# Layer 0's attention weights divided by their sums on POOL, batch by batch, and the engines' orders searched anew

## What was changed

Each batch's exponentials are scaled in place on POOL by the reciprocals of their sums, after the exponentials and before the transposes; sums0 and spread0 go, and heads0 multiplies with the bare mask. All four orders are new.

```diff
-                step(nc.gpsimd.memset(spread, 0.0))
-                nc.gpsimd.affine_select(out=spread.rearrange("r b (g m) -> r b g m", g=G), ...
...
+            def normalise0(b):
+                pool.wait_ge(s_rinv, b + 1)
+                for g in range(G):
+                    t, k = big[:, (b % 2) * G + g, 0:S], tile0(b, g)
+                    nc.gpsimd.tensor_scalar(t, t, rinv[:, k:k + 1], 1.0, ALU.mult, ALU.mult).then_inc(p_ready, 1)
...
-            def sums0(t):
-                wait_copied(dve, ("scores0", BT * t + BT - 1, G - 1))
-                nc.vector.reciprocal(rinv[:, 16 * t:16 * t + 16], rsum[:, 16 * t:16 * t + 16]).then_inc(s_rinv, 1)
-            def spread0(t):
-                key = ("spread0", t)
-                wait_filled(dve, key)
-                copied(nc.vector.tensor_tensor(rmask, bank(key).rearrange("p (b j q) -> p b j q", b=BT, j=HG),
-                                               broadcast(broadcast(mask4[:], 1, BT), 3, Q), ALU.mult), key)
-                wait_copied(dve, key)
+            def norm0(b):
+                k = tile0(b, 0)
+                wait_copied(dve, ("scores0", b, G - 1))
+                nc.vector.reciprocal(rinv[:, k:k + G], rsum[:, k:k + G]).then_inc(s_rinv, 1)
...
                 step(nc.vector.tensor_tensor(own.rearrange("p (b q j) -> p b j q", b=BT, j=HG),
-                                             acc.rearrange("p (b j q) -> p b j q", b=BT, j=HG), rmask, ALU.mult))
+                                             acc.rearrange("p (b j q) -> p b j q", b=BT, j=HG),
+                                             broadcast(broadcast(mask4[:], 1, BT), 3, Q), ALU.mult))
...
-            def sums0(t):
-                key = ("sums0", t)
-                pe.wait_ge(s_rinv, t + 1)
-                wait_bank_free(pe, key)
-                filled(tr(bank(key)[0:16, 0:P], rinv[:, 16 * t:16 * t + 16]), key)
-            def spread0(t):
-                key = ("spread0", t)
-                wait_copied(pe, ("sums0", t))
-                pe.wait_ge(consts_ready, 1)
-                wait_bank_free(pe, key)
-                for b in range(BT):
-                    ins = mm(bank(key)[:, P * b:P * b + P], spread[:, b, :], rT)
-                filled(ins, key)
             def p0T(b, c):
                 key = ("p0T", b, c)
                 if c == 0:
-                    wait_copied(pe, ("scores0", b, G - 1))
+                    pe.wait_ge(p_ready, G * (b + 1))
```

Of the orders, POOL's up to layer 0's experts (the other three are reshuffled in the same way, with norm0 on VectorE behind each batch's scores):

```diff
-start cnorm.0.0 cnorm.0.1 cnorm.0.2 consts cnorm.1.0 cnorm.1.1 cnorm.1.2 cnorm.2.0 cnorm.2.1 bias mask.0 cnorm.2.2
-cnorm.3.0 cnorm.3.1 cnorm.3.2 cnorm.4.0 cnorm.4.1 mask.1 cnorm.4.2 mask.2 cnorm.5.0 ln.1.0 mask.3 drms.0 cnorm.5.1
-cnorm.5.2 ln.2.0 cnorm.6.0 hid0.0.0
+start consts cnorm.0.0 cnorm.0.1 norm0.0 norm0.1 cnorm.0.2 cnorm.1.0 cnorm.1.1 mask.0 cnorm.1.2 norm0.2 norm0.3
+mask.1 mask.2 cnorm.2.0 norm0.4 bias cnorm.2.1 cnorm.2.2 ln.1.0 norm0.5 cnorm.3.0 cnorm.3.1 cnorm.3.2 cnorm.4.0
+norm0.6 cnorm.4.1 cnorm.4.2 mask.3 norm0.7 drms.0 cnorm.5.0 ln.2.0 hid0.0.0
```

More of the change, by code:

```diff
@@ L43 @@
 PE_ORDER = """
[L44 to L73, removed]
@@ L74 @@
-hid1.0.7 y1.0.5 linout.1 y1.0.6 y1.0.7 xT.6.1 b1.0 hid1.1.0 hid1.1.1 hid1.1.2 gate1.1 y1.1.0 hid1.1.3 y1.1.1
-hid1.1.4 y1.1.2 hid1.1.5 y1.1.3 hid1.1.6 y1.1.4 y1.1.5 hid1.1.7 y1.1.6 cwT1.1 y1.1.7 b1.1
+start prep.0.0 prep.0.1 prep.0.2 prep.1.0 scores0.0.0 scores0.0.1 scores0.0.2 bcast.0 scores0.0.3 prep.1.1 prep.1.2
+prep.2.0 scores0.1.0 scores0.1.1 scores0.1.2 prep.2.1 prep.2.2 scores0.1.3 p0T.0.0 weight.w13T.0 prep.3.0 av0.0.0
+p0T.0.1 weight.w13T.1 p0T.0.2 weight.w2T.0 weight.w13T.2 prep.3.1 p0T.0.3 weight.w2T.1 prep.3.2 p0T.1.0
@@ new lines @@
+weight.w13T.3 av0.0.1 p0T.1.1 rows prep.4.0 weight.w13T.4 p0T.1.2 weight.w13T.5 weight.w13T.6 weight.w13T.7
+weight.wkT.0 av0.0.2 av0.0.3 av0.1.0 av0.1.1 av0.1.2 prep.4.1 weight.w13T.8 prep.4.2 prep.5.0 p0T.1.3 scores0.2.0
+scores0.2.1 scores0.2.2 scores0.2.3 scores0.3.0 scores0.3.1 prep.5.1 prep.5.2 scores0.3.2 bcast.1 scores0.3.3
+av0.1.3 p0T.2.0 weight.m12.0 p0T.2.1 weight.wkT.1 av0.2.0 p0T.2.2 weight.w11T.0 weight.w11T.1 p0T.2.3 av0.2.1
+av0.2.2 av0.2.3 p0T.3.0 prep.6.0 p0T.3.1 scores0.4.0 scores0.4.1 scores0.4.2 scores0.4.3 scores0.5.0 av0.3.0
@@ new lines @@
+prep.6.1 weight.w11T.2 p0T.3.2 p0T.3.3 av0.3.1 scores0.5.1 scores0.5.2 scores0.5.3 lam_rows av0.3.2 av0.3.3
+weight.w11T.3 p0T.4.0 weight.w2T.2 p0T.4.1 out0.0 p0T.4.2 p0T.4.3 prep.6.2 scores0.6.0 av0.4.0 av0.4.1 xT.1.0
+prep.7.0 av0.4.2 scores0.6.1 scores0.6.2 scores0.6.3 dproj.0 p0T.5.0 dval.0 dscore.0 prep.7.1 weight.w11T.4 p0T.5.1
+weight.w11T.5 p0T.5.2 prep.7.2 weight.w11T.6 p0T.5.3 av0.4.3 p0T.6.0 av0.5.0 scores0.7.0 scores0.7.1 scores0.7.2
+scores0.7.3 av0.5.1 av0.5.2 weight.w11T.7 p0T.6.1 p0T.6.2 daT.0 weight.w12T.0 av0.5.3 dpv.0 av0.6.0 av0.6.1 av0.6.2
@@ new lines @@
+weight.w12T.1 weight.woT.0 p0T.6.3 weight.w12T.2 weight.w12T.3 av0.6.3 p0T.7.0 doT.0 p0T.7.1 weight.w12T.4 dout.0
+weight.w12T.5 p0T.7.2 weight.w12T.6 av0.7.0 p0T.7.3 xT.2.0 gate0.0 hid0.0.0 hid0.0.1 hid0.0.2 hid0.0.3 av0.7.1
+av0.7.2 av0.7.3 cwT0.0 y0.0.0 hid0.0.4 weight.w12T.7 hid0.0.5 y0.0.1 out0.1 hid0.0.6 xnT.0 hid0.0.7 y0.0.2 y0.0.3
+hid0.0.8 weight.g.0 y0.0.4 xT.1.1 dproj.1 y0.0.5 y0.0.6 dval.1 xnT.1 y0.0.7 y0.0.8 dscore.1 lat.0 q1.0.0 q1.0.1
+qkp.0.0 qkp.0.1 scores1.0.0 ownT.0 scores1.0.1 ownS.0 scores1.0.2 scores1.0.3 scores1.1.0 scores1.1.1 scores1.1.2
@@ new lines @@
+xnT.2 daT.1 xnT.3 scores1.1.3 p1T.0.4 dpv.1 scores1.2.0 scores1.2.1 p1T.0.0 p1T.0.1 p1T.0.2 p1T.0.3 av1.0.0 av1.0.1
+doT.1 av1.0.2 dout.1 p1T.1.4 av1.0.3 scores1.2.2 p1T.1.0 p1T.1.1 xT.2.1 scores1.2.3 p1T.1.2 hid0.1.0 gate0.1 av1.1.0
+scores1.3.0 hid0.1.1 p1T.1.3 scores1.3.1 scores1.3.2 hid0.1.2 xnT.4 hid0.1.3 cwT0.1 scores1.3.3 y0.1.0 av1.1.1
+hid0.1.4 hid0.1.5 y0.1.1 p1T.2.4 hid0.1.6 p1T.2.0 y0.1.2 y0.1.3 av1.1.2 hid0.1.7 av1.1.3 p1T.2.1 xnT.5 p1T.2.2
+p1T.2.3 p1T.3.4 y0.1.4 hid0.1.8 y0.1.5 av1.2.0 p1T.3.0 p1T.3.1 y0.1.6 av1.2.1 av1.2.2 p1T.3.2 y0.1.7 av1.2.3 p1T.3.3
@@ new lines @@
+y0.1.8 own.0 av1.3.0 av1.3.1 lat.1 av1.3.2 q1.1.0 q1.1.1 av1.3.3 qkp.1.0 qkp.1.1 oT1.0.0 ownT.1 oT1.0.1 ownS.1
+scores1.4.0 scores1.4.1 scores1.4.2 scores1.4.3 scores1.5.0 out1.0 scores1.5.1 scores1.5.2 xnT.6 scores1.5.3 p1T.4.4
+p1T.4.0 p1T.4.1 p1T.4.2 scores1.6.0 p1T.4.3 scores1.6.1 av1.4.0 xT.5.0 scores1.6.2 lin.0 p1T.5.4 av1.4.1 xnT.7
+p1T.5.0 av1.4.2 linout.0 scores1.6.3 scores1.7.0 p1T.5.1 p1T.5.2 xT.6.0 av1.4.3 p1T.5.3 hid1.0.0 scores1.7.1 gate1.0
+av1.5.0 scores1.7.2 av1.5.1 scores1.7.3 p1T.6.4 av1.5.2 p1T.6.0 p1T.6.1 p1T.6.2 av1.5.3 p1T.6.3 hid1.0.1 y1.0.0
@@ L76 @@
+p1T.7.4 av1.6.0 av1.6.1 own.1 av1.6.2 av1.6.3 y1.0.1 p1T.7.0 hid1.0.2 p1T.7.1 p1T.7.2 av1.7.0 p1T.7.3 av1.7.1
+av1.7.2 av1.7.3 y1.0.2 oT1.1.0 oT1.1.1 hid1.0.3 out1.1 hid1.0.4 y1.0.3 hid1.0.5 xT.5.1 y1.0.4 lin.1 hid1.0.6
+hid1.0.7 y1.0.5 linout.1 cwT1.0 y1.0.6 y1.0.7 xT.6.1 b1.0 hid1.1.0 gate1.1 hid1.1.1 hid1.1.2 hid1.1.3 y1.1.0 y1.1.1
+hid1.1.4 y1.1.2 hid1.1.5 y1.1.3 y1.1.4 hid1.1.6 y1.1.5 hid1.1.7 cwT1.1 y1.1.6 y1.1.7 b1.1
 """
 ACT_ORDER = """
-loads start prep.0.0 prep.0.1 prep.1.0 scores0.0.0 scores0.0.1 prep.0.2 prep.1.2 scores0.0.2 scores0.0.3 bcast.0
@@ L79 @@
[L79 to L97, removed]
+loads start prep.0.0 prep.0.1 prep.1.0 scores0.0.0 scores0.0.1 scores0.0.2 prep.1.1 scores0.0.3 prep.2.0 prep.1.2
@@ new lines @@
+scores0.1.0 scores0.1.1 prep.2.1 prep.2.2 scores0.1.2 p0T.0.0 scores0.1.3 weight.w13T.0 prep.3.0 p0T.0.2
+weight.w13T.1 p0T.0.1 weight.w13T.2 p0T.1.0 p0T.0.3 weight.w13T.3 rows weight.w13T.4 lam_dots p0T.1.2 weight.w13T.5
+prep.4.1 p0T.1.3 scores0.2.0 scores0.2.1 scores0.2.2 scores0.2.3 scores0.3.0 prep.5.1 scores0.3.1 scores0.3.2
+scores0.3.3 bcast.1 weight.w11T.0 weight.w11T.1 p0T.3.0 scores0.4.0 scores0.4.1 scores0.4.2 scores0.4.3 p0T.3.2
+scores0.5.0 p0T.3.3 scores0.5.1 scores0.5.2 weight.w11T.3 scores0.5.3 p0T.4.1 prep.6.2 scores0.6.0 xT.1.0 dproj.0
@@ new lines @@
+scores0.6.1 scores0.6.2 scores0.6.3 prep.7.1 weight.w11T.4 dsoft.0.0 p0T.5.1 prep.7.2 dsoft.0.1 weight.w11T.5
+p0T.5.2 weight.w11T.6 p0T.6.0 p0T.5.3 scores0.7.0 scores0.7.1 scores0.7.2 scores0.7.3 daT.0 p0T.6.1 weight.w11T.7
+dpv.0 weight.w12T.0 weight.w12T.2 weight.w12T.3 p0T.7.0 doT.0 weight.w12T.4 p0T.7.2 weight.w12T.6 xT.2.0 gate0.0
+hid0.0.0 hid0.0.1 hid0.0.2 act0.0.0 p0T.7.3 hid0.0.3 act0.0.1 act0.0.2 cwT0.0 hid0.0.4 act0.0.3 weight.w12T.7 xnT.0
+act0.0.4 hid0.0.5 hid0.0.6 hid0.0.7 act0.0.5 hid0.0.8 act0.0.6 xT.1.1 dproj.1 act0.0.7 act0.0.8 xnT.1 lat.0 q1.0.0
@@ new lines @@
+dsoft.1.0 dsoft.1.1 qk.0.0 qk.0.3 ownT.0 ownS.0 scores1.0.0 scores1.0.1 scores1.0.2 scores1.0.3 scores1.1.0
+scores1.1.1 xnT.2 scores1.1.2 dpv.1 xnT.3 p1T.0.0 scores1.1.3 p1T.0.3 doT.1 scores1.2.0 scores1.2.1 xT.2.1
+scores1.2.2 gate0.1 hid0.1.0 hid0.1.1 act0.1.0 p1T.1.3 scores1.2.3 scores1.3.0 hid0.1.2 cwT0.1 hid0.1.3 scores1.3.1
+scores1.3.2 act0.1.1 scores1.3.3 act0.1.2 hid0.1.4 act0.1.3 hid0.1.5 act0.1.4 hid0.1.6 act0.1.5 hid0.1.7 act0.1.6
```

(47 more changed lines are left out.)

36 lines of the change are left out of this document (18 added, 18 removed).

## What the kernel has to compute

```python
q = _split_heads(query @ Wq.T + bq, B, T)
k = _split_heads(key @ Wk.T + bk, B, key.shape[1])
v = _split_heads(value @ Wv.T + bv, B, value.shape[1])
scores = jnp.einsum('bhqd,bhkd->bhqk', q, k) / jnp.sqrt(jnp.float32(D_K)).astype(q.dtype)
weights = jax.nn.softmax(scores, axis=-1)
x = jnp.einsum('bhqk,bhkd->bhqd', weights, v)
...
return x @ Wo.T + bo
```

## The kernel as it stood

| | |
|---|---|
| time, median of 3 | 284.71 us (280.39 to 285.79) |
| the profiled execution's own time | 282.22 us |
| its span | 280.5 us |
| PE busy | 255.2 us (91%) |
| DVE busy | 215.9 us (77%) |
| ACT busy | 131.8 us (47%) |
| POOL busy | 100.9 us (36%) |

### One profiled run, no edit

The page is one execution under the profiler, slowest core; times in us unless marked ns, Lnnn a source line. Parts: engine busy times, 40 slices in busy tenths (PEclk is TensorE's granted clock), DMA queues, the critical chain, the costliest instruction groups (busy, mean ns, idle before and its releaser), DMA issues.

```text
span 280.5 us, 6000 instructions
## 1 busy us (share of the span) xinstructions
PE 255.2 (91%) x2051; PEld 188.9 (67%) x2051; DVE 215.9 (77%) x633; ACT 131.8 (47%) x344; POOL 100.9 (36%) x180
## 2 busy tenths in 40 slices
...
GB/s 169 350 322 65 317 249 76 2 2 39 0 115 89 65 40 0 4 0 13 26 2 2 1 1 2 0 2 22 19 0 0 1 2 1 2 1 0 12 2 9
DMA packets 16630, 14.20 MB, mean 51 GB/s; under 512 B 2422, under 2 KB 14168, under 8 KB 16472
## 3 DMA queue, kind: packets, MB, share of 16 engines
...
...
## 4 chain that ended last, share of the span: by engine, by line
PE 50%; DVE 24%; SPq 9%; issue 6%; POOL 4%; DMA 3%; ACT 3%; DVEq 0%; ACTq 0%; POOLq 0%
PE banks L1394 41%; SPq L484 9%; PE banks L1399 9%; DMA wraw<-in_L_ffn_w 3%; DVE nmax L1068 2%; DVE big L1086 2%; DVE x_sb L1297 1%; DVE pT L938 1%; DVE tmp L1308 1%; DVE hid L1366 1%; POOL small L578 1%; DVE sc L1244 1%; POOL big L659 1%; ACT big L776 1%; DVE small L1240 1%
## 5 line engine op out<-in xcount | busy, mean ns | idle before, releaser
L1399 PE MATMUL banks<-ident,big 128*128 128x128 f32 x256 | 36.1, 275 | 0.3
L1399 PEld LDWEIGHTS banks<-ident,big 128*128 128x128 f32 x256 | 29.7, 143 | 8.3 <-issue 6.8
L578 POOL TENSOR_TENSOR rstd<-rstd,minus_half 128x1 f32<-128x1 f32 (+2 forms) x19 | 14.4, 758 | 57.2 <-DVE rstd L952 47.5
L712 ACT ACTIVATE pT<-banks 128x512 f32<-128x512 f32 (+2 forms) x42 | 22.9, 548 | 19.0 <-PE banks L1399 11.4
L1394 PE MATMUL banks<-pT,ctx_sb 128*128 128x512 f32 x64 | 31.8, 593 | 0.0
L776 ACT ACTIVATE big<-big,nmax 128x544 f32<-128x544 f32 x32 | 23.8, 743 | 15.6 <-DVE nmax L1086 12.6
L776 ACT ACTIVATE big<-banks,nmax 128x512 f32<-128x512 f32 x32 | 21.6, 691 | 9.4 <-DVE nmax L1068 8.0
L1086 DVE CUSTOM_DVE_ANT_0 big<-banks,negmask,nlat 128x512 f32<-128x512 f32 x32 | 23.1, 744 | 3.2 <-PE banks L1394 2.5
L938 DVE COPY pT<-banks 128x512 f32<-128x512 f32 (+1 forms) x32 | 19.9, 633 | 6.6 <-PE banks L1399 6.5
L659 POOL TENSOR_SCALAR big<-big,rinv 128x512 f32<-128x512 f32 x32 | 21.7, 696 | 0.0
L1068 DVE TENSOR_REDUCE nmax<-banks 128x1 f32<-128x512 f32 x32 | 19.9, 681 | 1.3 <-PE banks L1394 1.2
...
## 6 DMA issues: line engine op xcount, KB each, us to landing
...
```

Of the source, the lines that this page charges most:

```text
L578: return nc.gpsimd.tensor_tensor(dst, src, minus_half[:, 0:src.shape[1]], ALU.pow)
L712: copied(nc.scalar.activation(dst, src, ACT.Copy), key)
L1399: return nc.tensor.transpose(dst, src, ident[0:k, 0:k])
```

## On the chip

Run time went up by 2.0%.

The kernel after takes 288.77 us (median of 10 runs, 286.51 to 293.12), the kernel before 284.14 us on the same chip; the ratio is 1.0204, 95% interval 1.0146 to 1.0261. It is slower by about 2% (1.5 to 2.6% by the interval), where 282 us had been forecast. The profiled execution of after took 291.62 us (span 289.4 us) at a mean granted clock of 0.965; undisturbed runs are some 3 us shorter, at 0.976 to 0.988, so its rows are read for mechanisms and the sizes come from the ratios.

What follows compares the result with a forecast made beforehand. TensorE was taken as the bound, except a chain at 80 to 95 us. TensorE work saved 2.8 us, the order perhaps 2, about 2 went back by drms.0: from 284.7 to 282 us, range 275.5 to 289.

Steps and rivals of the forecast that it cites:

- as throughput this costs little: POOL's 32 added scalings, 22.3 us in all, were said to fit, POOL being busy 1.72 of 15 us at 80 to 95 us.
- In the early batches weight transposes fill that time: Between each early batch's exponentials and transposes, about 3 us with scaling and reciprocal, TensorE would do weight transposes.
- The way to the slower side that the prediction named: 3 us unfilled for three later pairs of batches and drms.0 late: about 9 us, 293 us; slower by over 2% 0.17.
- Up to 2.8 us go onto that chain: In the last batch POOL scales ahead of drms.0, adding up to 2.8 us to the chain through layer 0's second attention.
- 2.8 us less TensorE work, of which I expect most to count: For two tiles TensorE loses a transpose of the reciprocals and four small matmuls each, 2.8 us in all, mostly saved time.
- The new order, perhaps 2 us in favour: The new order, its later stages shuffled without an evident loss, was put at perhaps 2 us gained.

Runs made afterwards that it cites:

- The old division in the new orders: The change's new orders with sums0 and spread0 put back to divide the product, scalings left out; 285.53 to 291.69 us, median 290.37, against 283.16 before.

## Looking back

### Why the prediction was wrong

The forecast was 282 us, about 1% faster; measured were 288.77 us, ratio 1.0204. The time lies inside the stated range, 275.5 to 289, but 0.23 us under its upper end, which speaks for the width of the range and not for the sum; the direction was wrong.

**Main cause.** The 32 scalings on POOL cost about 1.7 of the 2.04% by which the change is slower: with them left out and all else as in the change the kernel ran at 1.0035 (0.9983 to 1.0087) of the kernel before. They cost in two ways. As work: done on a spare buffer for which nobody waits, they still left the kernel at 1.017 (1.0099 to 1.0241). The same 614 instructions of VectorE were then busy 213.3 us, against 210.5 with the scalings left out and 214.7 in the change. The softmax of the first tile's second attention took 11.70 us, against 9.40 with the scalings left out and 9.26 in the kernel before; and TensorE waited 3.63 us to transpose its weights, against 1.31 with the scalings left out. As a wait: put into the old orders, where that softmax took 9.20 us and VectorE was busy 215.7 us in all (215.9 before), they made TensorE wait 8.3 us for POOL, and the kernel ran at 1.0341 (1.0264 to 1.0417).

**The step that failed: "as throughput this costs little".** POOL had the time for 22.3 us, and the size was right (22.7 us measured). But POOL's idle time from 80 to 95 us was not free: VectorE, which sets the pace there, was slowed by POOL's work beside it, for which the sum had no term. The prediction also took POOL's scalings as an addition to work that stays where it is; but POOL, busy 18.95 of 20 us from 30 to 50 us before, now stops there for each batch's reciprocals, and its context normalisation came to lie beside the softmax. The length of that softmax grows with POOL's busy time within it, over the kernels run ("moved": POOL does the context normalisation of three batches and a mask earlier, all else as in the change; the granted clock was 1.00 in each of these windows):

| kernel | POOL busy in the softmax, us | softmax, us |
|---|---|---|
| moved order, no scalings | 0.00 | 9.00 |
| before | 0.00 | 9.26 |
| old orders with scalings | 1.32 | 9.20 |
| moved order with scalings | 3.10 | 9.27 |
| new orders, no scalings | 5.14 | 9.40 |
| new orders, scalings of batches 0 to 5 only | 7.85 | 10.70 |
| new orders, scalings of batches 6 and 7 only | 8.19 | 10.90 |
| new orders, scalings on a spare buffer | 11.05 | 11.70 |
| after | 11.08 | 11.70 |

It is not in proportion: up to 5.14 us of POOL's work cost 0.4 us at most, as POOL was then done before the softmax's last four large products of SBUF tensors. And only part of that work is scaling; the rest is context normalisation and a mask. With the scalings of batches 0 to 5 only, no scaling lies in the softmax, and it still took 10.70 us.

**"In the early batches weight transposes fill that time"**: only partly. TensorE waited 4.1 us for the scalings, in four waits, the longest 1.7 us. The way to the slower side that the prediction named (3 us unfilled for three pairs of batches and drms.0 late, 9 us on 284.7, which is 293.7 and not the 293 it gave) was in part the right mechanism; in the old orders the waits came to 8.3 us. In the new ones it lacked the contention.

**"Up to 2.8 us go onto that chain" by drms.0, a power that POOL takes, behind the scaling of batch 7**: not so in the change. That scaling ran from 96.97 to 99.68 us, VectorE had drms.0's input ready at 99.70 us, and drms.0 began at 99.79 us. At most some 0.4 us can be put to that scaling, since the operation that makes the input was itself stretched beside it, from 0.17 to 0.48 us. In the old orders with scalings the step did hold: the input was ready at 100.71 us and drms.0 began at 102.64 us, right behind the scaling. In the change drms.0 came 6.5 us later than before because the softmax began 2.9 us later, took 2.4 us longer, and what follows it up to drms.0 took another 1.2 us.

**"2.8 us less TensorE work, of which I expect most to count"**: it did not show. The new orders without scalings have all of that saving and are still at 1.0035 (0.9983 to 1.0087). So the saving and the orders together, forecast as 4.8 us in favour, came to about 1 us against, between 0.5 us in favour and 2.5 us against. TensorE was busy 255.2 us in the kernel before and again 255.2 us in the moved order without scalings, both profiles at a mean granted clock of 0.976. One row that took the saving up is the products of layer 0's weights with the values: the same 256 instructions took 9.7 us in 13 groups before and 12.5 us in 21 groups after, part of them at half clock. Eight alone took 0.43 us, 32 in a row 1.08 us.

**"The new order, perhaps 2 us in favour"**: no run shows a gain, and two waits of TensorE grew with the new orders, with or without scalings. Ahead of a product of the first tile's experts it waited 2.1 to 2.5 us for VectorE, against 0.8 to 0.9 us in the old orders; and for the second tile's latents 2.31 us, against 0.97. From layer 1's first masked scores to these latents, every kernel whose other engines keep the new orders takes 49.2 to 49.3 us and both kernels with the old orders 47.4 us; but TensorE is busy 46.30 us in that stretch after and 44.69 before, so 1.6 us of its length is work that the new orders put there. The latents before, on VectorE:

```profile
188.86 0.35 DVE L955 TENSOR_SCALAR lat<-x_sb,mv,rstd 128x128 f32<-128x128 f32 x1 [0.68 <-POOL rstd L578]
189.24 0.29 DVE L1331 TENSOR_TENSOR lat<-lat,bcast 128x128 f32<-128x128 f32 x1
```

and after:

```profile
194.85 1.27 DVE L958 TENSOR_SCALAR lat<-x_sb,mv,rstd 128x128 f32<-128x128 f32 x1 [0.67 <-POOL rstd L577]
196.16 1.37 DVE L1328 TENSOR_TENSOR lat<-lat,bcast 128x128 f32<-128x128 f32 x1
```

beside POOL's context normalisation, which the new order of POOL leaves until there:

```profile
194.78 1.26 POOL L636 TENSOR_TENSOR ctx_sb<-ctx_sb,bcast 128x512 f32<-128x512 f32 x1
196.12 1.26 POOL L638 TENSOR_TENSOR ctx_sb<-ctx_sb,bcast 128x512 f32<-128x512 f32 x1
```

The two operations lose 0.92 and 1.08 us. That the longer wait for the latents comes from these rows is read from the trace; no run isolates it.

**What stays open.** The two costs do not add up. With POOL's other work moved off the softmax, the softmax took 9.27 us again, yet the kernel ran at 1.0258 (1.0202 to 1.0313); that order without scalings ran at 1.0104 (1.0036 to 1.0171). Leaving out the scalings of batches 6 and 7 alone gave 1.0177, those of 0 to 5 alone 1.0121. How the loss divides between wait, contention and half-clock stretches of TensorE, which differ between executions of one kernel, is not settled. The old division in the new orders took 285.53 to 291.69 us and settles nothing about the orders.
